# Cosformer attention and a binary feed-forward layer on one core: q kept in SBUF in place of a round trip through DRAM, and a new order around the step to attention

## Chip, core and metric

One core of a Trainium2 chip. The time is the device time of one execution in microseconds, the median of several. Matrix products run on TensorE (PE), elementwise work on VectorE (DVE), ScalarE (ACT) and GpSimd (POOL); SyncE (SP) issues most transfers. TensorE has two clock levels, 1.2 and 2.4 GHz; the profile gives the granted clock as a share of the higher.

## The reference

x is 2 sequences of 4096 tokens with 256 features, in fp32; 16 heads of 16.

```
a = layernorm(x)
q = relu(a Wq + bq);  k = relu(a Wk + bk);  v = a Wv + bv            # per head, 16 wide
q_, k_ = [q sin, q cos], [k sin, k cos]                              # by position in the sequence
kv = sum over tokens of k_ (x) v;  z = 1 / max(q_ . sum k_, 1e-4)
x = x + layernorm((q_ kv * z) Wo + bo)
h = [y, -y], y = layernorm(x)
h = 2 relu(s0 h K0);  h = 2 relu(s1 h K1);  h = s2 h K2              # K: +1 or -1; 512->1024->1024->256
x = x + layernorm(h)
```

Since kv is a sum over the whole sequence, no attention of a sequence can start before all its keys are done.

## The kernel before

The tokens are cut into 16 chunks of 512 (NB = 8 per sequence, NCH = 16 in all). A chunk is held as 128 partitions x 4 tokens x 256 features. Products keep fp32 precision by splitting an operand into a high and a low part: ScalarE writes the high part from PSUM, VectorE the low one (`split_x`, `split_att`, `split_x2`, `hidden`), and TensorE multiplies the pairs.

Every engine's program is written out by hand, and semaphores alone tie them. The stages, by TensorE's program:

- Projection of the chunks 0 to 7 (`project`): k and v (`project_kv`, four tiles), q (`project_q`), transposes of the next normalised chunk (`transpose_x`, line 433), then the sums of keys by values of the chunk before (`sums`, line 470). Line 415 is the helper through which nearly all matmuls go, line 499 is the attention's product.
- The step to attention, written out: `close_acc`, head matrices on VectorE, `attend(0)`, projection of chunks 8 to 11 mixed with attention and output projection (`project_o`) of chunks 0 to 2 and the first feed-forward chunk. `idle_products(12)` are matmuls with zeros in front of `project_o(0)`.
- `both(f)`, five times (f = 1 to 5): the feed-forward of chunk f, output projection and attention of the following ones and a projection of chunk f + 10.
- `ff_at(f)` for the rest of the chunks, without projections, and an end.

q of a chunk takes this way. ScalarE puts relu(q + bias) into `q_st` (`keep_q`, line 809, two head halves). SP stores it to DRAM in two transfers (`store_q`, line 332, cut so that each group of 16 rows is stored twice), and the next `keep_q` waits until both have landed. `load_rows` (lines 318 to 326) later loads the position rows, waits for the stores of that chunk and loads the two halves of `q_dup` (128 partitions, each head twice, for sin and cos). GpSimd (`q_even`, line 1520) and VectorE (`q_odd`, line 1159) multiply `q_dup` by the position rows into `qsc`, of which there are two buffers up to chunk 3, and `attend` reads that. x has one buffer, `xa`: `load_x(a)` (line 316) waits until the chunk before it is normalised (`s_xn`). The residual input and x1 share `x1n`: `store_x1(c)` (line 343), then `load_xr(c+1)` (line 338), which waits for the store to have landed; GpSimd adds into it (`add_x`, line 1527). SP's program is one queue:

```
load_x(2); store_q(0); load_rows(0); load_xr(0)                # then load_x(3) ...
```

After `attend`, ScalarE copies the even heads' numerators to `num_e` (`keep_even`, line 814), VectorE folds the denominators (`den`) and merges the numerators to `att` (`merge`, line 1178, which reads `num_e` and frees the PSUM banks `wp` and `yp` that TensorE waits for by `s_nm`), takes one reciprocal of 128 x 512 (`invert`, line 1187), spreads it (`spread`) and multiplies (`quotients`). In `both`, ScalarE normalises the output projection (`norm(ln_o, ...)`, line 792) and then runs `keep_even`.

Of the kernel before, what the change touches and what calls it, by code (L numbers as in the profile page):

```python
# [34 lines left out]
F32 = mybir.dt.float32  # L35
# [52 lines left out]
def build(nc, x, wq_t, wkv_t, wo_t, bq, bkv, bo, k0, k1, k2, scales, rows_d, cols_d, ident_d, mask_d, out):  # L88
    ctx = ExitStack()
    with ctx:  # L90
# [32 lines left out]
        q_st = sb("q_st", [P, KE, CH])  # L123
# [15 lines left out]
        qsc = (sb("qsc0", [P, 2, KE, CH]), sb("qsc1", [P, 2, KE, CH]))  # L139
# [3 lines left out]
        rec = sb("rec", [P, KE, CH])  # L143
# [5 lines left out]
        q_rows = nc.dram_tensor("q_rows", [NCH, 2 * P, KE * CH], F32, kind="Internal").ap()  # L149
        raw = qsc[0][:].rearrange("p s h c -> p (s h) c")  # L150
# [5 lines left out]
        h2_lo = sb("h2_lo", [P, KF, CH], F16)  # L156
        fo = sb("fo", [P, T, E])
# [60 lines left out]
        s_x0 = (sem("x0_low_loaded"), sem("x0_high_loaded"))  # L218
        s_xa = sem("xa_loaded")
# [32 lines left out]
        s_qst = sem("q_stored")  # L252
# [30 lines left out]
        def side(c):  # L283

            return c % 2 if isinstance(c, int) and c < 4 else 1

        def attended(c):

            return c - 1 if isinstance(c, int) and c < 4 else c
# [16 lines left out]

        FIRST_LOADS, SCALE_LOADS, LATE_LOADS = 4, 4, 5
# [4 lines left out]
        def _(sp):  # L312
            def load_x(a):
                src = pick(x_c, a)
                sp.wait_ge(s_xn, a * T)
                sp.dma_start(xa[:].rearrange("p t e -> p (t e)"), src).then_inc(s_xa, 16)

            def load_rows(c):
# [4 lines left out]
                rows_c = pick(q_rows, c).rearrange("(g e r) f -> e g r f", e=2, r=PW)  # L323
                sp.wait_ge(s_qst, c * 32 + 32)
                for e in range(2):
                    sp.dma_start(q_dup[:, e].rearrange("p k c -> p (k c)"), rows_c[e]).then_inc(s_qd, 16)

            def store_q(a):
                rows_a = pick(q_rows, a).rearrange("(m t r) f -> t m r f", t=2, r=HD)
                sp.wait_ge(s_q, a * KE + KE)  # L330
                for t in range(2):
                    sp.dma_start(rows_a[t], q_st[:].rearrange("p k c -> p (k c)")).then_inc(s_qst, 16)
# [19 lines left out]
            sp.dma_start(x_1[:].rearrange("p t e -> p (t e)"), x_c[1]).then_inc(s_xa, 16)  # L352
# [5 lines left out]
            for n in range(3):  # L358
                sp.dma_start(sv[:, n:n + 1], scales[n].to_broadcast([P, 1]),
                             allow_slow_non_contiguous=True).then_inc(s_scales, 16)  # L360
            sp.dma_start(k0_u8.bitcast(U32), k0.rearrange("(k p) f -> p k f", p=P)).then_inc(s_late, 16)
# [5 lines left out]
            load_x(2)  # L367
            store_q(0)
            load_rows(0)
            load_xr(0)  # L370
            for a in range(3, 6):
                load_x(a)
                store_q(a - 2)
            load_rows(1)
            for a in range(6, NB + 2):
                load_x(a)
                store_q(a - 2)
            load_rows(2)
            load_x(NB + 2)
            store_q(NB)  # L380
            store_x1(0)
            load_xr(1)
            store_q(NB + 1)
            load_rows(3)
            load_x(NB + 3)
            store_q(NB + 2)
            with sp.Fori(1, NB - 3) as f:
                load_x(f + (NB + 3))
                load_rows(f + 3)
                store_x1(f)  # L390
                load_xr(f + 1)
                store_q(f + (NB + 2))
            f = NB - 3
            load_rows(f + 3)
            store_x1(f)
            load_xr(f + 1)
            store_q(f + (NB + 2))
            with sp.Fori(NB - 2, NCH - 3) as f:
                load_rows(f + 3)
# [13 lines left out]
        def _(pe):  # L413
# [220 lines left out]
            idle_products(12, ffp[0])  # L634
# [147 lines left out]
        def _(act):  # L782
# [21 lines left out]
            def keep_q(a, banks=wp):  # L804
                for h in range(KE):
                    act.wait_ge(s_qp, a * KE + h + 1)
                    if h == 0:
                        after(act, s_qst, a * 32)
                    nc.scalar.activation(q_st[:, h, :], banks[h][:], ACT.Relu, bias=bq_col[:, h:h + 1]).then_inc(s_q, 1)  # L809

            def keep_even(c):
                act.wait_ge(s_atp, c + 1)
# [66 lines left out]
            keep_q(0)  # L879
# [5 lines left out]
            def project(a):  # L885
# [6 lines left out]
                keep_q(a)  # L892
# [11 lines left out]
            keep_q(a)  # L904
# [729 lines left out]
```

## Time and profile before

| | us |
|---|---|
| median of 3 runs | 977.24 (976.89 to 977.67) |
| the profiled execution | 979.44 |
| its span, first to last instruction | 977.8 |
| TensorE busy | 937.5 |
| TensorE's weight loads busy | 557.2 |
| VectorE busy | 645.4 |
| ScalarE busy | 440.7 |
| GpSimd busy | 100.5 |
| DMA | 74.65 MB, 76 GB/s over the span |

TensorE is busy nearly throughout, so the reading goes to where it is not: its waits, the chain that ended last in those stretches, and then the queue that the chain leads to. A busy TensorE at a lower granted clock is slower too.

### The profile page before, as it was taken

The numbers are of one execution on the slowest core, as the hardware profiler recorded it, in microseconds if no ns is written. First come the engines' busy times: TensorE is split into PE (matmuls) and PEld (weight loads), VectorE is DVE, ScalarE is ACT, GpSimd is POOL, SyncE is SP. The second block draws the span as 40 slices with busy tenths as digits, with TensorE's granted clock in tenths as the row PEclk, the third lists the DMA queues.
The fourth block names the chain that finished last, engine by engine and source line by source line (L and its number), as shares of the span: only waits on it lengthen the run. The fifth ranks groups of instructions, "written<-read, shape, count | busy, mean of one in ns | idle before, by whom it ended". The sixth has DMA issues, their size and how long they took to land.

```text
span 977.8 us, 17531 instructions
## 1 busy us (share of the span) xinstructions
PE 937.5 (96%) x6389; PEld 557.2 (57%) x6389; DVE 645.4 (66%) x1508; ACT 440.7 (45%) x876; POOL 100.5 (10%) x126
## 2 busy tenths in 40 slices
PE   9586998999999999999999999999999999999997
PEld 6465765575565656556564555555556464655544
DVE  7385789856675866767667676767585858575333
ACT  5374755554545444545434343444443434344232
POOL 0101011202002020110202020202020202011000
PEclk9888999999999999999999999999999999999999
DMA  7444442133050321403223122121213041111010
GB/s 242 138 141 140 141 144 94 70 93 93 1 161 23 109 73 37 145 0 116 45 80 84 74 45 75 43 97 21 97 21 106 12 118 43 21 43 22 1 22 22
DMA packets 25445, 74.65 MB, mean 76 GB/s; under 512 B 3904, under 2 KB 6720, under 8 KB 25408
## 3 DMA queue, kind: packets, MB, share of 16 engines
q1 hardware_dynamic: 23248, 66.30, 20.5%
q0 software_dynamic: 2160, 7.87, 5.1%
q8 instruction: 22, 0.36, 0.2%
q14 instruction: 15, 0.12, 0.0%
HBM read 41.13 MB, written 33.03 MB: 76 GB/s over the span
## 4 chain that ended last, share of the span: by engine, by line
PE 85%; DMA 5%; DVE 4%; ACT 4%; issue 1%; POOL 0%; SPq 0%; ACTq 0%; DVEq 0%; POOLq 0%
PE ffp L415 36%; PE wp L415 17%; PE acc L415 15%; PE yp L415 12%; DMA xa<-x 4%; PE acc L470 2%; PE wp L519 1%; PE wp L433 1%; ACT ob L792 1%; PE yp L499 1%; DMA q_rows<-q_st 1%; DVE ln_a_stats L1049 1%; ACT xn L792 1%; DVE att L1178 1%; ACT q_st L809 1%
## 5 line engine op out<-in xcount | busy, mean ns | idle before, releaser
L415 PE MATMUL ffp<-h_hi,w 128*128 128x512 f16 x704 | 267.3, 380 | 0.0
L415 PE MATMUL ffp<-h_lo,w 128*128 128x512 f16 x704 | 266.8, 379 | 0.0
L1044 DVE SCALAR_TENSOR_TENSOR h_lo<-ffp,h_hi 128x512 f16<-128x512 f32 x152 | 104.0, 688 | 145.6 <-ACT h_hi L849 145.4
L849 ACT ACTIVATE h_hi<-ffp 128x512 f16<-128x512 f32 x152 | 90.2, 593 | 170.5 <-PE ffp L415 170.4
L415 PE MATMUL acc<-h_hi,w 128*128 128x512 f16 x320 | 121.4, 379 | 0.0
L415 PE MATMUL acc<-h_lo,w 128*128 128x512 f16 x320 | 121.3, 379 | 0.0
L415 PEld LDWEIGHTS ffp<-h_hi,w 128*128 128x128 f16 x704 | 68.8, 98 | 88.9 <-issue 11.2
L415 PEld LDWEIGHTS ffp<-h_lo,w 128*128 128x128 f16 x704 | 69.0, 98 | 77.2
L415 PE MATMUL yp<-w,h_hi 128*128 128x256 f16 x496 | 110.4, 273 | 0.0
L415 PE MATMUL yp<-w,h_lo 128*128 128x256 f16 x496 | 110.2, 272 | 0.0
L1533 POOL DMA_DIRECT2D out<-fo x15 | 13.4, 892 | 562.6 <-ACT fo L855 526.4
L833 ACT ACTIVATE v_f<-kv,pos_cols 128x264 f32<-128x264 f32 x112 | 49.1, 509 | 34.5 <-DVE kv L1102 34.2
L1527 POOL TENSOR_TENSOR x1n<-ob,x1n 128x256 f32<-128x256 f32 x64 | 44.5, 719 | 139.7 <-ACT ob L792 139.7
L415 PEld LDWEIGHTS acc<-h_hi,w 128*128 128x128 f16 x320 | 31.3, 98 | 42.4 <-issue 6.7
L415 PEld LDWEIGHTS yp<-w,h_hi 128*128 128x128 f16 x496 | 48.5, 98 | 9.6 <-DVE h_lo L1044 2.5
L1187 DVE RECIPROCAL den<-den 128x512 f32<-128x512 f32 x16 | 53.6, 3349 | 0.1
L415 PEld LDWEIGHTS yp<-w,h_lo 128*128 128x128 f16 x496 | 48.6, 98 | 7.0
L415 PEld LDWEIGHTS acc<-h_lo,w 128*128 128x128 f16 x320 | 31.3, 98 | 35.9
L1044 DVE SCALAR_TENSOR_TENSOR h_lo<-acc,h_hi 128x512 f16<-128x512 f32 x40 | 27.5, 688 | 36.0 <-ACT h_hi L849 35.1
L415 PE MATMUL ffp<-x_hi,w 128*128 128x512 f16 x128 | 48.7, 380 | 1.3 <-DVE h_lo L1044 0.9
L1520 POOL TENSOR_TENSOR qsc<-q_dup,pos_rows 128x512 f32<-128x512 f32 x32 | 40.1, 1275 | 90.3 <-DMA q_dup<-q_rows 86.7
L415 PE MATMUL wp<-x_hi,w 128*128 128x512 f16 x128 | 48.5, 379 | 0.0
(245 smaller groups left out, 1679.8 us busy)
## 6 DMA issues: line engine op xcount, KB each, us to landing
q_rows<-q_st SPq DMA_DIRECT2D x32, 512.0 KB
q_dup<-q_rows SPq DMA_DIRECT2D x32, 512.0 KB
x1n<-x SPq DMA_DIRECT2D x16, 512.0 KB, 3.4
out<-x1n SPq DMA_DIRECT2D x15, 512.0 KB, 14.0
out<-fo POOLq DMA_DIRECT2D x15, 512.0 KB, 5.5
xa<-x SPq DMA_DIRECT2D x14, 512.0 KB, 7.6
pos_rows<-pos_rows_in SPq DMA_DIRECT2D x16, 256.0 KB, 8.7
h_hi<-k SPq DMA_DIRECT2D x2, 512.0 KB, 8.1
```

The source lines that it names most:

```text
L415: return nc.tensor.matmul(dst, lhs, rhs, start=start, stop=stop)
L433: last = nc.tensor.transpose(banks[h][:, t * P:(t + 1) * P], xn[:, t, h * P:(h + 1) * P], ident[:])
L470: last = nc.tensor.matmul(acc[u // (P // PW)][r, 0:2 * VW], k_f[:, t, u * PW:(u + 1) * PW], v_f[:, t, u].rearrange("p s c -> p (s c)"), st ...
L499: last = nc.tensor.matmul(bank_d[cols:cols + PW, :], hm[rows:rows + PW, d // 2, d % 2, :], qsc[side(c)][rows:rows + PW, d // 2, d % 2, :], ...
L792: nc.scalar.activation(dst[:, t, :], src[:, t, :], ACT.Identity, bias=ln.nmr[:, t:t + 1], scale=ln.rstd[:, t:t + 1]).then_inc(done, 1)
L833: nc.scalar.activation(v_f[:, t, :, s, :], kv[:, t, NP:2 * NP, :], ACT.Copy, scale=at).then_inc(s_vs, 1)
L849: nc.scalar.activation(dst, hidden_bank(n, second)[:], ACT.Relu).then_inc(s_hh, 1)
L1044: return nc.vector.scalar_tensor_tensor(out=dst, in0=src, scalar=scalar, in1=hi, op0=sign_op, op1=ALU.subtract)
L1187: nc.vector.reciprocal(den[:], den[:]).then_inc(s_rden, 1)
L1520: nc.gpsimd.tensor_tensor(qsc[side(c)][:, 0, h, :], q_dup[:, 0, h, :], pos_rows[:], ALU.mult).then_inc(s_qs, 1)
L1527: nc.gpsimd.tensor_tensor(x1n[:, t, :], ob[:, t, :], x1n[:, t, :], ALU.add).then_inc(s_x1n, 1)
L1533: pool.dma_start(dst, fo[:].rearrange("p t e -> p (t e)"), accum_op=ALU.add).then_inc(s_free, 16)
```

## The change

- `q_st` is replaced by `q_all`, one tensor for 8 chunks, into which `keep_q(a, pos)` writes slot pos = a mod 8. The DRAM tensor, `store_q` and the wait for its landing are gone. `load_rows` copies q from `q_all` to `q_dup` by 16 transfers, of 16 partitions x 2 x 512 elements (64 KB) each.
- To make room, `qsc0` (and the staged weights `raw`) lie in `h2_lo` and serve chunk 0 only; all others use `qsc1`, so `q_even(2)` and `q_odd(2)` wait for `attend(1)`. `rec` is `num_e`; so `keep_even` waits for the quotients before.
- SP: `load_x(2)` stands ahead of the feed-forward weights and waits for chunk 0's normalisation only (chunk 1 has its own buffer and now its own semaphore `s_xb`).
- Step to attention: 5 idle products for 12; ScalarE takes `split_att(0)` between the two halves of `keep_q(NB)`; the reciprocal is two halves, in chunk 1 placed after the hidden tiles 0 and 5; `q_odd(2)` ahead of the wait for it; `scale_v` and `relu_k` of chunk 9 and the parts of `merge(2)` take other places.
- `both`: `keep_even(c + 1)` ahead of the normalisation.

```diff
-        q_st = sb("q_st", [P, KE, CH])
+        q_all = sb("q_all", [P, KE, L])
...
+        qsc1 = sb("qsc1", [P, 2, KE, CH])
...
+        rec = num_e
...
+        qsc0 = h2_lo[:].bitcast(F32).rearrange("p k c -> p (k c)")
...
-            return c % 2 if isinstance(c, int) and c < 4 else 1
+            return 0 if isinstance(c, int) and c == 0 else 1
...
-            return c - 1 if isinstance(c, int) and c < 4 else c
+            return 0 if isinstance(c, int) and c < 2 else c
...
-                sp.wait_ge(s_xn, a * T)
+                sp.wait_ge(s_xn, T if isinstance(a, int) and a == 2 else a * T)
...
-            def load_rows(c):
+            def load_rows(c, pos):
...
-                rows_c = pick(q_rows, c).rearrange("(g e r) f -> e g r f", e=2, r=PW)
-                sp.wait_ge(s_qst, c * 32 + 32)
-                for e in range(2):
-                    sp.dma_start(q_dup[:, e].rearrange("p k c -> p (k c)"), rows_c[e]).then_inc(s_qd, 16)
-
-            def store_q(a):
-                rows_a = pick(q_rows, a).rearrange("(m t r) f -> t m r f", t=2, r=HD)
-                sp.wait_ge(s_q, a * KE + KE)
-                for t in range(2):
-                    sp.dma_start(rows_a[t], q_st[:].rearrange("p k c -> p (k c)")).then_inc(s_qst, 16)
+                sp.wait_ge(s_q, c * KE + KE)
+                for g in range(P // PW):
+                    for e in range(2):
+                        for t in range(2):
+                            r, n = g * PW + t * HD, g * PW + e * HD
+                            sp.dma_start(q_dup[r:r + HD, e], q_all[n:n + HD, :, bass.ds(pos * CH, CH)]).then_inc(s_qd, 16)
...
+            load_x(2)
             sp.dma_start(k0_u8.bitcast(U32), k0.rearrange("(k p) f -> p k f", p=P)).then_inc(s_late, 16)
...
-            idle_products(12, ffp[0])
+            idle_products(5, ffp[0])
...
             def keep_even(c):
+                after(act, s_att, c * KE)
                 act.wait_ge(s_atp, c + 1)
...
-            keep_q(NB, ffp)
-            split_x(NB + 1)
+            keep_q(NB, 0, ffp, (0,))
             split_att(0, 0)
             split_att(0, 1)
+            keep_q(NB, 0, ffp, (1,))
+            split_x(NB + 1)
...
-            for t in range(T):
-                scale_v(NB + 1, t, 1, 1)
             split_att(1, 0)
             split_att(1, 1)
+            scale_v(NB + 1, 0, 1, 1)
+            scale_v(NB + 1, 1, 1, 1)
             hidden(0, 9)
             keep_even(2)
+            scale_v(NB + 1, 2, 1, 1)
+            scale_v(NB + 1, 3, 1, 1)
...
+                keep_even(c + 1)
                 norm(ln_o, c, ob, ob, s_on)
-                keep_even(c + 1)
...
+            def invert(c, parts=(0, 1)):
                 dve.wait_ge(s_den, c * G + G)
-                nc.vector.reciprocal(den[:], den[:]).then_inc(s_rden, 1)
+                for i in parts:
+                    m = slice(i * CH // 2, (i + 1) * CH // 2)
+                    nc.vector.reciprocal(den[:, m], den[:, m]).then_inc(s_rden, 1)
...
-            invert(1)
             for n in range(0, 8):
                 hidden(0, n)
-            dve.wait_ge(s_rden, 2)
+                if n in (0, 5):
+                    invert(1, (n // 5,))
+            q_odd(2)
+            dve.wait_ge(s_rden, 2 * 2)
             spread()
-            q_odd(2)
             quotients(1)
             hidden(0, 8)
-            split_att(1, 0)
             dve.wait_ge(s_kr, (NB + 1) * T)
             for t in range(T):
                 relu_k(NB + 1, t, 1)
+            split_att(1, 0)
             split_att(1, 1)
+            odd_den(2, 0)
             hidden(0, 9)
             dve.wait_ge(s_atl, 2 * KE)
-            merge(2)
+            merge_num(2, 0)
+            odd_den(2, 1)
+            merge_num(2, 1)
             even_den(2)
```

## Rows read from the trace of the kernel before

**Rows 1.** The page: TensorE's busy time, its 40 slices and its granted clock.
```profile
PE 937.5 (96%) x6389; PEld 557.2 (57%) x6389; DVE 645.4 (66%) x1508; ACT 440.7 (45%) x876; POOL 100.5 (10%) x126
...
PE   9586998999999999999999999999999999999997
...
PEclk9888999999999999999999999999999999999999
```

**Rows 2.** TensorE's waits: line waited for, total us, times, longest us.
```profile
PE wp L433 <- ACT q_st L809: 22.2, 4, 14.1
PE wp L415 <- DVE att L1178: 5.2, 6, 1.7
```

**Rows 3.** Chain that ended last, first 200 us: start us, us, what.
```profile
18.01 8.74 DMA q_rows<-q_st
...
28.58 17.82 DMA xa<-x
...
73.02 14.81 DMA xa<-x
```

**Rows 4.** Timeline of SP's queue, early: start us, us of issue, transfer, count.
```profile
17.16 1.48 SPq L332 DMA_DIRECT2D q_rows<-q_st  x2
```

**Rows 5.** Timeline of GpSimd, early; in brackets its idle time before.
```profile
44.06 2.48 POOL L1520 TENSOR_TENSOR qsc<-q_dup,pos_rows 128x512 f32<-128x512 f32 x2 [27.14 <-DMA q_dup<-q_rows]
```

**Rows 6.** DMA view of 640 to 700 us, 40 slices: busy tenths of 16 engines.
```profile
DMA  0547222222118009910000000000000033822222
```

**Rows 7.** Timeline of TensorE: starts of chunks 1 and 2, transposes after two stalls.
```profile
19.51 0.39 PE L415 MATMUL ffp<-wkv_hi,att_hi 128*128 128x512 f32 x1
...
30.45 0.50 PE L415 MATMUL ffp<-wkv_hi,xt_hi 128*128 128x512 f32 x1
...
53.14 1.97 PE L433 MATMUL wp<-ident,xn 128*128 128x128 f32 x8 [14.06 <-ACT q_st L809]
...
94.57 1.96 PE L433 MATMUL wp<-ident,xn 128*128 128x128 f32 x8 [7.50 <-ACT q_st L809]
```

**Rows 8.** Windows: busy (count) PE, PEld, DVE, ACT, POOL, clock, DMA.
```profile
38.60:53.10 14.50, 0.48 (x3) 0.04 (x1) 6.54 (x20) 4.38 (x9) 2.48 (x2) 0.63 0.27 105
...
98.40:110.00 11.60, 11.60 (x113) 9.49 (x109) 8.51 (x23) 7.49 (x17) 0.00 (x0) 0.91 0.45 138
```

**Rows 9.** The page, DMA issues: engine, count, KB each, median us to landing.
```profile
x1n<-x SPq DMA_DIRECT2D x16, 512.0 KB, 3.4
...
out<-x1n SPq DMA_DIRECT2D x4, 128.0 KB, 1.9
```

**Rows 10.** Chain that ended last, the step to attention.
```profile
138.86 1.31 DVE att_lo L1202 x2
...
147.25 2.84 POOL x1n L1527 x4
...
157.78 3.35 DVE den L1187
...
177.91 0.67 DVE att L1178
```

**Rows 11.** Timeline of ScalarE in `both`, f = 1.
```profile
295.91 2.06 ACT L792 ACTIVATE ob<-ob,ln_o_nmr,ln_o_rstd 128x256 f32<-128x256 f32 x4
297.88 1.24 ACT L814 ACTIVATE num_e<-yp,mask 128x512 f32<-128x512 f32 x2
```

**Rows 12.** Timeline of VectorE in `both`, f = 1.
```profile
296.65 0.74 DVE L1174 TENSOR_SCALAR den<-wp,mask 128x512 f32<-128x512 f32 x1
298.58 0.75 DVE L1178 SCALAR_TENSOR_TENSOR att<-wp,mask,num_e 128x512 f32<-128x512 f32 x1 [1.18 <-ACT num_e L814]
```

**Rows 13.** Timeline of SP's queue in `both` and in the last loop.
```profile
332.28 2.30 SPq L326 DMA_DIRECT2D q_dup<-q_rows  x2
...
641.82 1.33 SPq L326 DMA_DIRECT2D q_dup<-q_rows  x2
```

**Rows 14.** Timeline of GpSimd in the last loop.
```profile
669.01 2.77 POOL L1527 TENSOR_TENSOR x1n<-ob,x1n 128x256 f32<-128x256 f32 x4 [6.97 <-ACT ob L792]
```

## What the change will do to the time

> **What bounds the kernel now.** The page first: TensorE (PE) is busy for 96% of the span, and its slices are nines from the tenth on; only the first nine, some 220 us, hold gaps and a granted clock under full [rows 1]. So there are 40 us of idle to be had, nearly all early. Its waits say which: 22.2 us before the transposes of line 433, released by q_st, in four pieces (14.1 the longest), and 5.2 us before the matmuls that reuse bank wp, released by the merge of the attention (line 1178), in six pieces, one of 1.7 and so five of 0.7 [rows 2]. The chain of waits shows what is behind the first: not q_st but the DMA of the next x chunk, x(3). It is issued at 28.58 and takes 17.82 us, and SP issued it that late because its queue stood waiting for q's store to DRAM, 8.74 us. At 73.02 x(6) takes 14.81 us likewise [rows 3]. GpSimd shows why x is slow: it gets the two q_dup loads, issued from 26.75 (18.01 + 8.74), at 44.06 [rows 5]. That is 1 MB in 17.3 us, and x(3) is queued behind it. In the last loop, where such a load runs alone, slice after slice has only 2 tenths of the DMA engines busy [rows 6]: the transfer is narrow. After the two stalls (14.06 and 7.50 us) PE does eight transposes in 1.97 and 1.96 us [rows 7], at the lower of its two levels (1.2 of 2.4 GHz): the window of the stall has a granted clock of 0.63, and even the one from 98.4 on, with PE wholly busy, 0.91 [rows 8].
>
> A word on that narrowness. The Trainium skill ("DMA: Bandwidth & Descriptors", section "Why a DMA increments its semaphore by 16 and not by 1") says that a DMA runs on the largest number of engines up to 16 that divides the slowest dimension of both sides; for these loads, whose DRAM side begins with 4 groups, that is 4. By this rule, the trace agrees (2 of 10 busy is 3 to 4 of 16), and a copy of 16 partitions would run on all 16.
>
> **Stage 1, projection of chunks 0 to 7.** Removed per chunk: two stores, the wait for their landing, two loads. Added: 16 issues on SP of 64 KB each, for chunk 0 ahead of x(3), for chunk 1 ahead of x(6). load_x(2) goes out earlier, which gains nothing: VectorE was busy until it took x(2), with no wait. What is an issue worth? 0.74 us (half of 1.48) for the first stores of q [rows 4], 0.67 in the last loop, 1.15 in `both`, where the rings were full (half of 1.33 and of 2.30) [rows 13]; x loads take 0.3 to 0.4. I take 0.6, between the plain load and the first stores, since these copies have two dimensions a side. Then, for x(3): q(0) is kept at 17.2; 16 x 0.6 = 9.6 makes 26.8; the residual's load 0.5; x(3) is issued at about 27.8. One 512 KB load lands in 3.4 us [rows 9], two behind each other in about 5: 32.8 where it was 46.4 (28.58 + 17.82). From there to PE's transposes the trace needs 53.14 - 46.40 = 6.7: they start at 39.5. PE ran out of work 14.06 before 53.14, at 39.1. The stall shrinks from 14.06 to 0.4.
>
> Unhindered, PE goes from chunk to chunk in 30.45 - 19.51 = 10.9 us [rows 7]; a load of 3.4 and the 6.7 of the chain fit. For x(6), load_rows(1) gives SP 9.6 us and 0.4 to 2.4 for the position rows between two x loads 10.9 apart: late by 1 us at most, with a margin of 0.8. The stall of 7.50 goes. The low clock goes with the stalls: 0.9 us at each of the two transposes, as much at the sums behind the second, 0.6 at those behind the first, and 0.09 x 11.6 = 1.0 in the window after: 4.3. Sum: 13.7 + 7.5 + 4.3 = 25.5, less 2 for what may be left of either stall: **-23.5**. What hides the new issues is that SP has nothing else to do in those 10 us; without that cover each 0.1 us an issue costs 1.6 us twice. Bounds: at 0.35 an issue -26; at 1.15 both x loads are 8.8 us later, stalls of 9.2 and 8 come back, and -7 is left.
>
> No row shows a copy of 16 partitions in flight. The nearest are the four 128 KB stores at the end, 1.9 us from issue to landing, and 3.4 us for 512 KB [rows 9]: a price between a share of the bandwidth, 3.4/8 = 0.4 us for 64 KB, and the whole 1.9 if they run one by one. I take 0.4 to 0.6, the pace of the issues, because the 512 KB loads of the start, issued 0.5 us apart, land about 5 us after issue each, so they overlap.
>
> The Trainium skill ("SBUF — State Buffer", section "Door 1: The DMA port swizzle") has 16 adjacent partitions reach 4 of 16 ports at 104 GB/s. An estimate by that page is 0.63 us for 64 KB, 10 us a chunk: the sum would be the same within 1 us. No run here shows it yet.
>
> **Stage 2, the step to attention.** att_lo(0) ends at 140.17 (138.86 + 1.31) [rows 10] and releases project_o(0), because on ScalarE q and x stood before att_hi. Now att_hi follows the quotients, and 5 idle products stand where 12 did: project_o starts at about 139.5, -0.7. The reciprocal of 3.35 us at 157.78 made PE wait 1.0 us for the first hidden tiles; in halves it costs 0.3 there and 0.4 before layer 1, so little. But merge(2), for which PE waits till 178.58 (177.91 + 0.67) [rows 10], now has relu_k and half of scale_v out of the chain: about -0.9. Together **-1.6**. Against: q_even(2), 2.5 us on GpSimd (as the one at 44.06), has to wait for attend(1), since one buffer is gone, and stands ahead of add_x(0), which starts at 147.25. attend(1) ends at 144.6, so q_even(2) ends at 147.1, just free; if not, up to 2.5 us come onto the path, as VectorE, ScalarE and PE wait for x1. Range -3 to +1.5.
>
> **Stage 3, `both`, five iterations.** ScalarE runs the normalisation, 2.06 us, and then keep_even, 1.24 [rows 11]; VectorE waits 1.18 for it [rows 12] and PE 0.7 for VectorE [rows 2]. With keep_even first, the merge is 1.2 us sooner: the 0.7 goes, and PE has no other wait in these iterations. What is late next? The attention is there at 296.65, so the normalisation starts at 297.9, 2 us later. GpSimd's additions (2.77 us, as at 669.01 [rows 14]) then end near 301.4, when VectorE, ahead by 1.2, comes for them: nothing lost. **-3.5**, bounds -3.5 and 0. keep_even's new wait, for the quotients of the chunk before (rec shares num_e), was met half an iteration ago.
>
> **The last loop** has no idle on PE. SP: 16 issues from 641.82 at 0.7 [rows 13] end at 653; the store (3.5) and the load of the residual (3.4) land by 660, and GpSimd wants it at 669.01 [rows 14]. In `both` the margin is of the same size. Nothing changes up to 1.2 us an issue. **0.**
>
> **Sum.** 23.5 + 1.6 + 3.5 = 28.6; the profiled execution's 979.44 becomes 950.8. The runs' median is 2.2 lower than that execution: 948.6, called **949.0**.
>
> **Rivals.** (1) Copies or issues cost 0.8 to 1.15 us, as at 332.28. The two stalls stay in part, the time is 955 to 965. For: the rings are full of weights at 15 us. Against: every issue of over 0.8 us stands behind a narrow transfer or the weights, and most of these go. Chance 0.22. (2) Slower: the copies run one by one and pay their whole latency. At 1.9 us [rows 9] 16 take 30 us: x(3) comes 7 us later than now, x(6) 12, and in the last loop the residual lands near 679 for 669, 10 us in each of seven rounds, some 8 in each of `both`: about 1100. It decides from 1.45 us a copy: 0.85 x 32 = 27 us, the whole gain. Against it stands the overlap of the first loads. Chance 0.06. The Trainium skill (the page on DMA, section "Rules for kernel authors") speaks for it: it would coalesce small transfers, those under 64 KB being mostly overhead. (3) GpSimd's new wait turns stage 2 against the change: 951 to 954. Chance 0.10. (4) Both stalls and all of stage 2's bound: 943 to 945. Chance 0.05. (5) PE's wait for x was something else's, and nothing changes: 0.02. The forecast itself, 945.5 to 953: 0.55.
>
> The range takes in the forecast, (3) and most of (1): 944 to 963. Differences under 0.2%, 2 us, can't be told from none. Faster 0.92 (all but two), same 0.02, slower 0.06.
>
> **What would show it.** After: no PE wait above 2 us at line 433; x(3) landed near 33 us; closing of the sums near 98 us for 122; SP issues of 0.6; a clock near 1 in the slices 2 to 4; the wait of wp on att gone from `both`. What would make it wrong: issues above 1 us, a wait on line 433 that stays, or a new wait for x1n in the loops.

## The result, and the profile after

The changed kernel takes 950.86 us (median of four runs, 949.32 to 952.25) where the kernel before took 977.45 beside it (976.89 to 977.89): a ratio of 0.9728, with a 95% interval of 0.9711 to 0.9745. The profiled execution took 949.32 us, with a span of 947.6.

The chain of waits cuts the span into four parts, by three of its starts: TensorE closing the sums over the keys and values, the first layer of chunk 1 (the end of the step to attention), and the second closing of sums, behind the rounds of `both`. The table is worked out from these starts, for every kernel of this study whose parts matter (us):

```
kernel                           stage 1   step   both    rest    span
before                             122.1   98.2   276.8   480.7   977.8
after                               97.8   97.2   271.9   480.7   947.6
q path alone                        97.8  100.2   276.8   480.7   955.5
8 wide loads per chunk             108.8  100.1   276.8   480.7   966.4
x loads ahead of q's loads         118.6   96.9   276.8   480.7   973.0
32 copies per chunk                118.0   97.2   271.9   489.6   976.7
q_even(2) behind add_x(0)           98.1   95.3   271.9   480.7   946.0
attention's split late              98.8   98.1   271.9   480.7   949.5
reciprocal whole                    97.9   97.6   271.9   480.7   948.1
values first                        97.5   99.5   271.9   480.7   949.6
before, q_even(2) waits            122.1   98.7   276.7   480.7   978.1
even heads behind the norm         100.0   98.3   276.8   480.7   955.8
best version looked for             97.9   95.3   272.0   480.6   945.8
```

So the change is worth 24.3 us in stage 1, 1.0 in the step, 4.9 in `both` and nothing behind them.

The step needs a table of its own, since TensorE's clock at its beginning moves it: 0.83 or 1.00 granted in the first 10 us after the sums close (windows), and both with one and the same program of the step (before, and the x loads ahead of q's loads). Its three legs are the closing of the sums to the first matmul of project_o, from there to ScalarE's normalisation of x1, and from there to the first layer of chunk 1 (us, from the starts in the timelines):

```
kernel                       clock   to project_o   to norm of x1   to chunk 1
before                       0.83       18.1            11.9           68.2
q path alone                 0.83       18.1            13.8           68.3
8 wide loads per chunk       0.83       18.4            11.8           69.8
x loads ahead of q's loads   1.00       16.6            12.0           68.3
before, q_even(2) waits      1.00       16.7            13.7           68.2
after                        0.83       17.2            13.9           66.2
32 copies per chunk          1.00       17.2            13.9           66.2
q_even(2) behind add_x(0)    0.83       17.1            12.0           66.2
attention's split late       0.83       18.1            13.8           66.2
reciprocal whole             0.83       17.1            13.9           66.5
values first                 1.00       17.2            13.9           68.5
```

The page of the changed kernel: TensorE's busy time, slices and granted clock, and three groups of DMA issues.

```profile
PE 930.0 (98%) x6382; PEld 553.4 (58%) x6382; DVE 652.4 (69%) x1524; ACT 441.0 (47%) x876; POOL 100.9 (11%) x126
...
PE   9999889999999999999999999999999999999997
...
PEclk9999999999999999999999999999999999999999
...
q_dup<-q_all SPq DMA_DIRECT2D x256, 64.0 KB
...
out<-x1n SPq DMA_DIRECT2D x15, 512.0 KB, 2.8
...
xa<-x SPq DMA_DIRECT2D x14, 512.0 KB, 3.4
```

Its waits of TensorE, as in [rows 2]:

```profile
PE wp L509 <- ACT ob L782: 2.0, 1, 2.0
...
PE wp L423 <- ACT q_all L797: 1.8, 2, 1.3
...
PE wp L405 <- DVE att L1173: 0.4, 1, 0.4
```

The holes of [rows 1] are gone, and with them the low clock of the first slices. The transposes (line 433, now 423) wait 1.8 us for 22.2, bank wp 0.4 for 5.2.

SP's queue in stage 1, from its timeline (start us, us of issue, transfer, count):

```profile
17.21 11.44 SPq L330 DMA_DIRECT2D q_dup<-q_all  x16
28.69 0.58 SPq L336 DMA_DIRECT2D x1n<-x  x1
29.32 19.38 SPq L318 DMA_DIRECT2D xa<-x  x3
...
50.17 10.36 SPq L330 DMA_DIRECT2D q_dup<-q_all  x16
```

What waits for it: GpSimd for the copies, VectorE for x(3), and TensorE behind VectorE's and ScalarE's work on x(3) (timelines; idle time before in brackets).

```profile
30.60 2.56 POOL L1526 TENSOR_TENSOR h_lo<-q_dup,pos_rows 128x512 f32<-128x512 f32 x2 [14.20 <-DMA q_dup<-q_all]
```
```profile
33.49 1.41 DVE L1042 BATCH_NORM_STATS2 ln_a_stats<-xa 128x6 f32<-128x256 f32 x4 [2.46 <-DMA xa<-x]
```
```profile
40.40 1.09 PE L423 MATMUL wp<-ident,xn 128*128 128x128 f32 x8 [1.28 <-ACT q_all L797]
```

Chunk 0's q is on all its partitions at 30.6, two microseconds behind the last issue, where it was there at 44.06 [rows 5]. x(3) leaves at 29.32, no sooner than the 28.58 of before, but it is there at 33.5 for 46.4 [rows 3]: 4.2 us under way for 17.8. The stall of 14.06 is 1.28 [rows 7]. At x(6) there is none.

### The profile page after: what moved, and what is told of

The parts are those of the page before. It is cut to its first block, busy times and chain, and to the rows that moved or that the text cites. A ratio compares the mean times of both kernels' runs of the same rounds, so it can differ in the third digit from the quotient of the medians.

```text
span 947.6 us, 17768 instructions
## 1 busy us (share of the span) xinstructions
PE 930.0 (98%) x6382; PEld 553.4 (58%) x6382; DVE 652.4 (69%) x1524; ACT 441.0 (47%) x876; POOL 100.9 (11%) x126
## 4 chain that ended last, share of the span: by engine, by line
PE 90%; DVE 6%; ACT 1%; SPq 1%; DMA 1%; issue 1%; ACTq 0%; DVEq 0%
PE ffp L405 39%; PE wp L405 17%; PE acc L405 15%; PE yp L405 13%; PE acc L460 2%; PE wp L509 1%; PE yp L489 1%; PE wp L423 1%; SPq L330 1%; DMA xa<-x 1%; DVE den L1189 1%; DVE h_lo L1037 1%; DVE att L1173 0%; ACT xn L782 0%; DVE ln_a_stats L1042 0%
## 5 line engine op out<-in xcount | busy, mean ns | idle before, releaser
L1189 DVE RECIPROCAL den<-den 128x256 f32<-128x256 f32 x32 | 53.9, 1723 | 0.0
L405 PE MATMUL wp<-x_lo,w 128*128 128x512 f16 x128 | 48.5, 379 | 0.0
```

Source lines behind the costliest of these rows:

```text
L405: return nc.tensor.matmul(dst, lhs, rhs, start=start, stop=stop)
L1189: nc.vector.reciprocal(den[:, m], den[:, m]).then_inc(s_rden, 1)
```

## Experiments

### The path of q alone

Everything of the change that deals with q's way, the shared buffers and their waits too, with the orders of before: SP's order, ScalarE's and VectorE's in the step, the normalisation ahead of the even heads.

```diff
@@ in the kernel before
-    rows_c = pick(q_rows, c).rearrange("(g e r) f -> e g r f", e=2, r=PW)
-    sp.wait_ge(s_qst, c * 32 + 32)
...
+    sp.dma_start(q_dup[r:r + HD, e], q_all[n:n + HD, :, bass.ds(pos * CH, CH)]).then_inc(s_qd, 16)
...
@@ attended(c), which GpSimd and VectorE wait for before they write qsc
-    return c - 1 if isinstance(c, int) and c < 4 else c
+    return 0 if isinstance(c, int) and c < 2 else c
```

> The kernel before with the path of q alone changed (q_all, 16 copies a chunk, the buffers that make room for it, q_even(2) waiting for attend(1)); the order of the step to attention, of ScalarE in both and the place of load_x(2) stay. My theory (the wait of x(3) and x(6) behind q's transfers carries the gain): the sums close near 98 us for 122.1, both keeps its 58.3 us a round, and the step to attention is 1 to 2 us longer than before because q_even(2) now runs on GpSimd beside small VectorE operations. Time about 954 (951 to 957). Rival (much of the 27 us is owed to the new orders): 960 or more.

Measured: 957.84 us, ratio 0.9799 (0.9783 to 0.9815). Stage 1 ends at 97.8, as in the changed kernel: the earlier load of x(2) is worth nothing, and the path of q is all of stage 1's gain. `both` is at its 276.8 of before. But the step is 2.0 us longer than before. GpSimd and VectorE show why; first GpSimd's timeline in this kernel:

```profile
120.48 2.55 POOL L1509 TENSOR_TENSOR qsc<-q_dup,pos_rows 128x512 f32<-128x512 f32 x2 [22.29 <-PE acc L488]
124.97 2.81 POOL L1516 TENSOR_TENSOR x1n<-ob,x1n 128x256 f32<-128x256 f32 x4 [1.93 <-ACT ob L781]
```

and the chain of waits (start us, us, what):

```profile
120.64 1.16 DVE ln_o_d L1044
...
121.87 1.20 DVE ln_o_d L1047
```

GpSimd is free 1.9 us before the addition wants it, so it isn't its queue that costs. Two operations of VectorE on 128x4 elements take over 1.1 us each, on the path, while q_even(2) runs. It is the step's second leg that grew, 11.9 to 13.8.

### Wide loads, q still through DRAM

The kernel before, with each load of q_dup cut into four of 32 rows: the same bytes, on more DMA engines.

```diff
@@ load_rows of the kernel before
 for e in range(2):
-    sp.dma_start(q_dup[:, e].rearrange("p k c -> p (k c)"), rows_c[e]).then_inc(s_qd, 16)
+    for g in range(P // PW):
+        sp.dma_start(q_dup[g * PW:(g + 1) * PW, e].rearrange("p k c -> p (k c)"),
+                     rows_c[e, g]).then_inc(s_qd, 16)
```

> The kernel before with its two q_dup loads per chunk cut into eight of 32 rows (8 issues for 2), so that the slowest dimension of a load is 32 in place of 4; the same bytes over DRAM, the stores and the wait for them stay. Theory (the loads are slow because they run on 4 of 16 DMA engines): a chunk's q_dup loads land in some 5 us in place of 17, the stall ahead of the transposes of chunk 3 shrinks from 14.1 to about 6 (the wait for the store and 3.6 us more of issues remain), that of chunk 6 from 7.5 to about 1, time about 961 (957 to 966). Rival (the round trip over DRAM itself is slow, 100 GB/s whatever the shape): no change of either stall, 977 or above by the added issues.

Measured: 964.78, ratio 0.9864 (0.9848 to 0.9881). SP's timeline, then GpSimd's:

```profile
28.10 3.59 SPq L327 DMA_DIRECT2D q_dup<-q_rows  x8
```
```profile
34.84 2.52 POOL L1522 TENSOR_TENSOR qsc<-q_dup,pos_rows 128x512 f32<-128x512 f32 x2 [18.16 <-DMA q_dup<-q_rows]
```

The same 1 MB lands in 6.7 us (34.84 - 28.10) where two loads took 17.3 [rows 5], and stage 1 gives 13.3 us of its 24.3. The narrow transfer was over half of the fault. What is left of it, 11.0 us, comes with the way through DRAM, as the path of q alone has none of it: the stores, the wait for them, the loads. No run parts these. One thing to see is that x(3) leaves 2.9 us later than in the changed kernel, at 32.20 for 29.32 (SP's timeline). The profiled execution, 968.15, is also the slowest of its four by 3.3 (the others took 964.68 to 964.85), so 13.3 may be too little.

### The order alone

The kernel before with x(3) and x(6) issued ahead of the loads of q.

```diff
@@ SP's queue of the kernel before
-load_rows(0)
-load_xr(0)
 for a in range(3, 6):
     load_x(a)
     store_q(a - 2)
...
+    if a == 3:
+        load_rows(0)
+        load_xr(0)
...
+    if a == 6:
+        load_rows(1)
```

> The kernel before with SP's order alone changed: load_rows(0) and the load of the residual behind load_x(3) and store_q(1), load_rows(1) behind load_x(6). Theory (narrow loads of q block whatever x load comes next): x(3) and x(6) land in time, but x(4) and x(7) now stand behind the q_dup loads and are 4 to 6 us late each; time about 965 (961 to 969). Rival (it was the order only, and q's path need not be changed): both stalls go and nothing takes their place, 953 to 956.

Measured: 975.50, ratio 0.9987 (0.9976 to 0.9998), ten us short of what was expected. Its chain of waits:

```profile
37.24 16.70 DMA xa<-x
...
81.08 15.15 DMA xa<-x
```

and its waits of TensorE:

```profile
PE wp L432 <- ACT q_st L808: 18.7, 4, 8.2
```

The stall moves on by one chunk. x(4) and x(7) now stand behind the narrow loads and take 16.7 and 15.2 us as x(3) and x(6) did. The expectation had them 4 to 6 us late each; TensorE stalls 7.78 and 8.17 for them, and 2.19 for x(3) (its timeline). All that is won is 18.7 us of waits for 22.2. Neither order hides a load of q that takes over 10.9 us, a chunk's time, as the next x has to follow it.

### Twice the issues

The changed kernel with each copy cut in two: 32 issues of 32 KB per chunk.

```diff
@@ load_rows of the changed kernel
-sp.dma_start(q_dup[r:r + HD, e], q_all[n:n + HD, :, bass.ds(pos * CH, CH)]).then_inc(s_qd, 16)
+for k in range(KE):
+    sp.dma_start(q_dup[r:r + HD, e, k], q_all[n:n + HD, k, bass.ds(pos * CH, CH)]).then_inc(s_qd, 16)
```

> The changed kernel with each copy cut in two (32 issues of 32 KB a chunk). Theory (SP's issue time, 0.65 us each, is the price of the copies and is hidden only just ahead of x(3) and x(6)): SP is 10 us later at both, a stall of some 9 to 11 us before chunk 3 and of 7 to 8 before chunk 6 comes back, with 2 to 4 us of low clock; the loops hide it, the last one with nothing to spare. Time about 971 (967 to 976). Rival (bytes in flight are the price): issues of half the size take half the time in the rings, and the time stays within 3 us of 950.9.

Measured: 979.59, ratio 1.0014 (1.0004 to 1.0023): the whole gain is gone. Stage 1 is 20.2 us longer, as expected. What was missed is the last part, 8.9 us longer. SP's timeline in the last loop, then GpSimd's:

```profile
635.49 22.20 SPq L331 DMA_DIRECT2D q_dup<-q_all  x32
...
660.96 0.34 SPq L337 DMA_DIRECT2D x1n<-x  x1
```
```profile
664.46 2.78 POOL L1534 TENSOR_TENSOR x1n<-ob,x1n 128x256 f32<-128x256 f32 x4 [9.61 <-DMA x1n<-x]
```

A half of a copy has the same price as a whole one, 22.20/32 = 0.69 us: SP is paid per issue. It isn't the DMA engines that hold it up: in stretches of such copies alone they are busy for 61% with 64 KB (660 to 669 us of the changed kernel) and for 22% with 32 KB (640 to 656 here). With 22 us of issues the residual's load goes out so late that GpSimd waits for it and no longer for ScalarE, and six rounds take 48.0 to 48.3 us for 46.7.

The changed kernel shows how near this was. The same views of it:

```profile
658.37 11.04 SPq L330 DMA_DIRECT2D q_dup<-q_all  x16
...
672.72 0.34 SPq L336 DMA_DIRECT2D x1n<-x  x1
```
```profile
685.58 2.77 POOL L1533 TENSOR_TENSOR x1n<-ob,x1n 128x256 f32<-128x256 f32 x4 [6.97 <-ACT ob L782]
```

The residual leaves at 672.72 and lands 3.3 later, 9.5 before GpSimd takes it. 11.2 us more of copies (22.20 - 11.04) overrun that by 1.6, which is the price of a round just measured (48.3 - 46.7).

### The even heads behind the normalisation

```diff
@@ ScalarE in both, the changed kernel
-keep_even(c + 1)
 norm(ln_o, c, ob, ob, s_on)
+keep_even(c + 1)
```

> The changed kernel with keep_even back behind the normalisation in both. Theory (the merge's wait for num_e is what stops PE once a round): PE's wait of 0.7 us on bank wp comes back and each of the five rounds is 58.2 to 58.3 us for 57.3, the time 4.8 us up, 955.7. Rival (the rounds got shorter because SP and q's path are freer): no change from 950.9.

Measured: 955.89, ratio 0.977 (0.9752 to 0.9788); `both` is back at 276.8 us, and the wait too. Its waits of TensorE:

```profile
PE wp L405 <- DVE att L1173: 3.9, 6, 0.7
```

So this exchange of two lines carries all of stage 3, `both`. (The profiled execution, 957.55, is the slowest of its five, and the 2.3 us more in stage 1 and the 1.1 in the step are its own: by the medians the run is 5.0 above the changed kernel, near the 4.9 of `both`.) It is 4.9 us where the five waits add up to 3.5. In the changed kernel ScalarE and VectorE stand thus (timelines, one round):

```profile
270.38 1.26 ACT L804 ACTIVATE num_e<-yp,mask 128x512 f32<-128x512 f32 x2 [0.62 <-PE wp L489]
271.54 2.07 ACT L782 ACTIVATE ob<-ob,ln_o_nmr,ln_o_rstd 128x256 f32<-128x256 f32 x4
```
```profile
271.11 0.75 DVE L1173 SCALAR_TENSOR_TENSOR att<-wp,mask,num_e 128x512 f32<-128x512 f32 x1
```

VectorE's 1.18 of idle [rows 12] is gone. The matmuls of the kernel before show why it counts more than it says (timeline of TensorE, one round):

```profile
299.63 0.38 PE L415 MATMUL ffp<-h_lo,w 128*128 128x512 f16 x1
300.70 0.50 PE L415 MATMUL wp<-wkv_hi,xt_hi 128*128 128x512 f32 x1 [0.69 <-DVE att L1178]
301.04 0.39 PE L415 MATMUL wp<-wkv_lo,xt_hi 128*128 128x512 f32 x1
```

The last one ahead of the wait starts at 299.63 and the first behind it at 300.70, 1.07 later; the trace puts 0.69 of that down as idle, since it counts from the modelled end of a matmul, 0.38 behind its start. In a full pipe the next one starts after 0.22 to 0.24. So 0.83 was lost there, and the matmul behind it took 0.34 to the next for 0.23: 0.94 in all, and five times that is 4.7.

### q_even(2) where VectorE doesn't need the port

The first experiment had shown two tiny operations of VectorE held up beside q_even(2). Here it goes behind add_x(0), and waits for VectorE's statistics of x1.

```diff
@@ GpSimd, the changed kernel
-q_even(2)
 add_x(0)
+pool.wait_ge(ln_2.s_nmr, 1)
+q_even(2)
```

> The changed kernel with q_even(2) on GpSimd moved from ahead of add_x(0) to behind it, waiting for the second norm's shift. Theory (two small VectorE operations with both inputs in SBUF stood still while GpSimd's two products ran, 1.16 and 1.26 us for 0.16): they take 0.16 again, ln_o's variance is ready 2.1 us sooner, PE's wait before the transposes of x2(0) shrinks from 2.0 to near 0, time 1.5 to 2.1 us down, 949. Rival (the operations waited for something else, such as their own input): they stay at 1.2 us and the time is the same.

Measured: 947.81 (947.63 to 949.8), ratio 0.9694 (0.9675 to 0.9714): the step is 1.9 us shorter, and its second leg is back at 12.0. VectorE and GpSimd in the changed kernel:

```profile
119.70 1.16 DVE L1048 TENSOR_TENSOR ln_o_d<-ln_o_stats 128x4 f32<-128x4 f32 x1
120.78 0.15 DVE L1049 TENSOR_TENSOR ln_o_d<-ln_o_stats 128x4 f32<-128x4 f32 x1
120.86 1.26 DVE L1051 TENSOR_TENSOR ln_o_d<-ln_o_stats 128x4 f32<-128x4 f32 x1
```
```profile
119.55 2.55 POOL L1526 TENSOR_TENSOR qsc<-q_dup,pos_rows 128x512 f32<-128x512 f32 x2 [21.38 <-PE acc L489]
```

and in this one:

```profile
119.98 0.17 DVE L1048 TENSOR_TENSOR ln_o_d<-ln_o_stats 128x4 f32<-128x4 f32 x1
120.07 0.16 DVE L1049 TENSOR_TENSOR ln_o_d<-ln_o_stats 128x4 f32<-128x4 f32 x1
120.14 0.16 DVE L1051 TENSOR_TENSOR ln_o_d<-ln_o_stats 128x4 f32<-128x4 f32 x1
```

In the changed kernel GpSimd does two operations of 1.28 us, from 119.55 to 120.83 and to 122.1. VectorE's first ends at 120.86 and its third at 122.12: each is over when an operation of GpSimd is. The one between them, of 0.15, starts at 120.78, where one operation of GpSimd ends and the next begins, and isn't held up. Apart from GpSimd's they take 0.17 and 0.16, and the 2.1 us are gone from the operations, 1.9 of them from the path. TensorE's wait for x1, which was expected to go nearly to nothing, went only from 2.0 to 1.4 (waits, line 509). The Trainium skill ("SBUF — State Buffer", section "🔬 SBUF: two separate sides") calls the port that these two engines share an exclusive lock, which an operation of VectorE with two SBUF inputs contends for with one of GpSimd that reads SBUF, the other fully blocked; the trace agrees, and the rule would have given this result as a rival: an operation of 0.16 us lasts until one of 1.28 is over.

The same thing happens in `both` of the changed kernel, once in each of the five rounds. One of them, on VectorE and on GpSimd:

```profile
276.64 1.25 DVE L1049 TENSOR_TENSOR ln_d<-ln_stats 128x4 f32<-128x4 f32 x1
```
```profile
275.37 2.51 POOL L1526 TENSOR_TENSOR qsc<-q_dup,pos_rows 128x512 f32<-128x512 f32 x2 [0.34 <-POOL x1n L1533]
```

Here it costs nothing: the list of TensorE's waits has none between 196 and 467 us. With the even heads behind the normalisation VectorE comes for the statistics 4.3 us after GpSimd's start (282.07 for 277.74) and meets nothing, and yet the rounds are longer. What an operation held up is worth depends on whether it lies on the path.

### The wait alone, in the kernel before

```diff
@@ GpSimd, the kernel before
+pool.wait_ge(s_atp, 2)
 q_even(2)
 add_x(0)
```

> The kernel before with one wait added: GpSimd starts q_even(2) after attend(1), as in the changed kernel; all else, both qsc buffers too, stays. Theory (GpSimd's products and VectorE operations with two inputs in SBUF exclude each other): the two operations of ln_o at 144.9 and 145.1 take 1.2 us in place of 0.16, the step to attention is 1.3 to 2.1 us longer, the time 978.8 to 979.6 beside a kernel before of 977.5. Rival (the wait itself costs nothing, since q_even(2) is done when add_x(0) wants GpSimd): no change.

Measured: 979.45 (twelve runs, 977.58 to 982.46), ratio 1.0013 (1.0003 to 1.0023). VectorE's timeline:

```profile
143.45 1.07 DVE L1055 TENSOR_TENSOR ln_o_d<-ln_o_stats 128x4 f32<-128x4 f32 x1
...
144.51 1.26 DVE L1058 TENSOR_TENSOR ln_o_d<-ln_o_stats 128x4 f32<-128x4 f32 x1
```

That is 1.4 above the kernel before beside it (978.08), as expected. The second leg is 13.7 us for 11.9, with nothing changed but the place in time of q_even(2). The whole step is only 0.5 longer, because in this execution TensorE's clock was full at its beginning and project_o started 1.4 earlier (16.7 for 18.1). Against the execution with the x loads ahead, whose step has the program of before and whose clock was full too, the step is 1.7 longer (98.7 for 96.9).

### Three orders of the step, undone one by one

The q path alone has a step of 100.2 us, the changed kernel 97.2, both at the clock of 0.83: the orders are worth 3.0 there, 0.9 in the first leg and 2.1 in the third. First the early split of the attention, with the 12 idle products:

```diff
@@ the changed kernel
-idle_products(5, ffp[0])
+idle_products(12, ffp[0])
...
-keep_q(NB, 0, ffp, (0,))
+keep_q(NB, 0, ffp)
+split_x(NB + 1)
 split_att(0, 0)
 split_att(0, 1)
-keep_q(NB, 0, ffp, (1,))
-split_x(NB + 1)
```

> The changed kernel with 12 idle products again and, on ScalarE, both halves of keep_q(8) and split_x(9) ahead of split_att(0). Theory: project_o(0) starts 0.7 to 1.0 us later and all of the step follows: 0.7 to 1 us up, 951.7. Rival (PE has slack there, it waits 2.0 us later on for x2): no change.

Measured: 951.16 (949.43 to 952.28), ratio 0.9718 (0.9698 to 0.9738). The first leg is 0.9 longer in this execution, yet the medians differ by 0.3, less than the runs scatter. The table has a likely reason: with the order of before this leg is 18.1 us at the low clock (18.4 once) and 16.6 to 16.7 at the full one, with the new order 17.1 to 17.2 at both. So the early split, together with the 5 idle products, wins 0.9 where the clock is low and loses 0.5 where it is full. That this is what evens out the medians is not shown, as only the profiled executions tell their clock in this stretch. TensorE's timeline in the changed kernel shows what bounds it now:

```profile
114.03 1.25 PE L405 MATMUL ffp<-zero_w 128*128 128x512 f16 x5 [1.02 <-ACT q_all L797]
```

The five idle products wait for q's second half, which ScalarE now keeps behind the split; at the full clock (values first) this wait is 2.26.

Second, the halved reciprocal:

```diff
@@ VectorE, the changed kernel
+invert(1)
 for n in range(0, 8):
     hidden(0, n)
-    if n in (0, 5):
-        invert(1, (n // 5,))
```

> The changed kernel with both halves of the reciprocal of chunk 1 back ahead of hidden tile 0; merge(2), relu_k, scale_v stay in their new places. Theory (of the 3 us that the orders of the step give, the halves give little on PE): the wait of about 1 us ahead of hidden tile 4 comes back in place of 0.2 and of the waits before layer 1, and the time rises by 0 to 0.7 us, 950.9 to 951.6. Rival (the halves carry the step's gain): 1.5 us or more up, 952.4.

Measured: 950.28 (949.74 to 950.81), ratio 0.9713 (0.97 to 0.9725): no difference in the runs, 0.3 us in the third leg. Its waits of TensorE have the wait for the first hidden tiles again:

```profile
PE ffp L405 <- DVE h_lo L1037: 0.9, 1, 0.9
```

Third, the values and the first half of the split ahead again, and the merge of chunk 2 in one piece:

```diff
@@ ScalarE and VectorE, the changed kernel
+for t in range(T):
+    scale_v(NB + 1, t, 1, 1)
 split_att(1, 0)
 split_att(1, 1)
-scale_v(NB + 1, 0, 1, 1)
-scale_v(NB + 1, 1, 1, 1)
 hidden(0, 9)
 keep_even(2)
-scale_v(NB + 1, 2, 1, 1)
-scale_v(NB + 1, 3, 1, 1)
...
+split_att(1, 0)
 for t in range(T):
     relu_k(NB + 1, t, 1)
-split_att(1, 0)
 split_att(1, 1)
-odd_den(2, 0)
 hidden(0, 9)
...
-merge_num(2, 0)
-odd_den(2, 1)
-merge_num(2, 1)
+merge(2)
```

> The changed kernel with one of the three order changes of the step to attention undone: on ScalarE all four scalings of v (scale_v of chunk 9) stand again ahead of the attention's split (split_att(1)) and of keep_even(2), and on VectorE the first half of split_att(1) stands again ahead of relu_k, and the merge of chunk 2 is again one piece behind hidden(0, 9). Whole-step budget by stages of the profiled executions: the orders of the step are worth 3.0 us against the q path alone, of which the earlier attention split of chunk 0 has shown 0.9 and the halved reciprocal 0.4. Theory: the rest, 1.7 us, hangs on this order, because attention 2's denominators and values stand behind it in the chain (den and att at 149.96 to 153.2, then PE's wp matmuls at 153.3). Expected: the matmuls that reuse wp start 1.2 to 2.0 later than 153.3 while the first hidden tile stays at 135.6, the step is 97.2 + 1.7 = 98.9 us, `both` stays at 271.9 us, and the time is 952.5, from 951.8 to 953. Rival, that the three orders are worth something only together (each hides behind the others): under 0.7 us, 950.5 to 951.5, and the step stays within 0.7 of 97.2.

Measured: 952.85 (951.27 to 953.91), ratio 0.9747 (0.9734 to 0.976), the third leg 2.3 us longer. Its waits of TensorE:

```profile
PE wp L405 <- DVE att L1171: 1.7, 1, 1.7
```

This wait, 1.3 above the 0.4 of the changed kernel, belongs to the order. The other 1.0 of the leg does not: this execution had a granted clock of 0.83 between 127.5 and 137.5, and the first eight matmuls of chunk 0's first layer took 2.77 us from start to start (133.79 to 136.56) where those of the changed kernel took 1.73 (133.94 to 135.67). The ratio's interval overlaps that of the changed kernel, so it is the profile that bears the 1.3, with the 1.0 told apart by this reading and not by a run. With the reciprocal's 0.3 it makes 1.6 of the third leg's 2.1.

### The best version looked for

The changed kernel with q_even(2) late and x(3) ahead of the 16 copies of chunk 0.

```diff
@@ SP's queue, the changed kernel (GpSimd as in the experiment with q_even(2))
-load_rows(0, 0)
-load_xr(0)
 for a in range(3, 6):
     load_x(a)
+    if a == 3:
+        load_rows(0, 0)
+        load_xr(0)
```

> As the run with q_even(2) later, and x(3) issued ahead of the 16 copies of chunk 0. Theory: the wait of 1.28 us before the transposes of chunk 3 goes, since x(3) lands near 31 us, and the copies, done near 40, are still in time for chunk 0's q products near 45 and for x(4): 1.3 us under the run before it, about 947.5. Rival (x(4) now stands behind the copies): the wait moves to chunk 4, same time as the run before it.

Measured: 947.90 (947.03 to 948.54), ratio 0.9686 (0.9668 to 0.9705), the same as with q_even(2) alone. VectorE's timeline:

```profile
44.66 1.41 DVE L1043 BATCH_NORM_STATS2 ln_a_stats<-xa 128x6 f32<-128x256 f32 x4 [3.06 <-DMA xa<-x]
```

Now x(4) is behind the copies, as x(4) was behind the narrow loads in the experiment on the order, and chunk 4 waits for what chunk 3 no longer does: 1.39 us before the transposes at 51.37. The 1.3 us hoped for did not come. Both versions with q_even(2) late are 3 us faster than the changed kernel by the medians, 1.6 and 1.8 by the spans of the profiled executions (947.6 less 946.0 and 945.8).

## Why the prediction was right, and where it was not

**The time.** 949.0 was forecast, from 944 to 963, and 950.86 came. The sum of the terms was 28.6 us and the profiled executions differ by 30.1 (979.44 - 949.32): stage 1 and `both` gave 0.8 and 1.4 more than their terms, the step 0.6 less. Against that, the correction of 2.2 from the profiled execution to the median did not carry over. The profiled execution of before was slower than its runs, that of after is the fastest of its four. By medians the change gave 26.6. That 949.0 lies so near is therefore in part luck.

**Stage 1: -23.5 forecast, -24.3 measured,** and for the reason given, the loads ahead of x. The other delay that was read, SP waiting for q's store before it issued x(3), is gone too, but the 16 issues take up what it gave: x(3) leaves 0.7 us later than before, and what shrank is its time under way. What stood wrong in the sizes is small: an issue costs 0.65 to 0.72 here and not 0.6 (11.44 and 10.36 for 16), so x(3) left at 29.32 for 27.8, landed at 33.5 for 32.8, and the transposes began at 40.4 for 39.5. A stall of 1.28 is left where 0.4 was worked out; the 2 us set aside for such a rest covered it. That x(2)'s earlier load gains nothing was right (the q path alone). 20.0 of the 24.3 are waits of TensorE that are gone: 20.4 from the transposes' wait for q_st (22.2 - 1.8), less 0.4, as their wait for xn grew from 0.2 to 0.6. What is left over is 4.3, as much as was worked out for the low clock, and the granted clock is 1.00 now in the windows that hold the former stalls.

```profile
28.60:53.10 24.50, 23.07 (x276) 18.67 (x279) 17.87 (x48) 17.00 (x37) 2.56 (x2) 1.00 0.35 109
53.10:74.00 20.90, 20.66 (x192) 16.71 (x188) 18.30 (x46) 15.31 (x34) 2.52 (x2) 1.00 0.41 93
```

(Windows of the changed kernel, columns as in [rows 8].) The step "x is slow because the loads ahead of it are narrow" holds by the wide loads, 6.7 us for 17.3.

**The step to attention: -1.6 forecast, -1.0 measured,** near only since two errors had opposite signs. The orders were taken at 0.7 + 0.9 and gave 3.0: the first leg's 0.9 was well read, though only for the low clock in which the execution of before stood, and the third leg's 2.1 was read as 0.9. The step that failed is "q_even(2) ends at 147.1, just free", which puts its price at nothing. GpSimd's queue was looked at, and it was free, by 1.9 us. What was not looked at is the engine beside it: q_even(2) moved into the time of VectorE's statistics and held them up, 1.9 us on the path. Rival (3) had the right operation and a bound that holds this price, "up to 2.5 us", by the wrong mechanism, lateness of add_x(0).

**`both`: -3.5 forecast, -4.9 measured.** The mechanism was right (the exchange undone brings all of it back), the term was read too low: 0.7 of idle at five places, where each is a loss of 0.94 to 0.97. The bound, "the 0.7 goes", was no bound.

**The last loop: 0 forecast, 0 measured,** and the margin that was worked out holds: a residual that lands 9.5 us early allows (11.04 + 9.5)/16 = 1.28 us an issue, for 1.2 in the text.

**The rivals.** (1) fell with 0.65 to 0.77 an issue over all chunks of the changed kernel. That the rings were full where an issue was dearer is an inference of the prediction; the traces show durations alone. (2), slower by copies that cost more, is not what the changed kernel does. The run with 32 issues gives it the price, 22 us a chunk, and the time comes back at the places that it named: stage 1 and the residual's load. Its point lies somewhat lower than 1.45 us a copy: at 21.09/16 = 1.32 in stage 1 and 22.20/16 = 1.39 in the loops the time was already that of before, since the loops pay from 1.28 on. Where the Trainium skill ("DMA: Bandwidth & Descriptors", section "Rules for kernel authors") would coalesce small transfers, the runs say for these 64 KB ones: eight transfers of 128 KB gave 964.8 and sixteen of 64 KB 957.8, as these need no way through DRAM, but in the changed kernel thirty-two of 32 KB lose it all (979.6). The estimate from the 104 GB/s of 16 partitions (0.63 us a copy, the Trainium skill, "SBUF — State Buffer", section "Door 1: The DMA port swizzle") lands on the measured pace, yet halved copies keep the pace at half the bytes: here it is the issue that sets it. (4) and (5) had no part.

**What stays open.** 0.5 us of the step's third leg, and why TensorE's clock at its beginning is 0.83 in some executions and 1.00 in others. So a single profiled execution can't tell which of two orders of the first leg is better. Nor is it shown which part of the way through DRAM makes up the 11.0 us that wide loads leave.

## What to carry to other kernels

A DMA that waits in a queue is charged with all that stands ahead of it: read the width and the duration of the transfer in front first, and mend that, since here a new order only passed the stall to the next load. When an operation is moved to a free engine's queue, look also at what its neighbour does in that time, down to its smallest operations on the path. A price per issue is a price for every queue round: work out how many issues the next transfer's margin allows, here 1.28 us each for sixteen.

## What the runs showed of the hardware

A tensor_tensor of VectorE on 128x4 elements from SBUF takes 0.16 us. One that began while GpSimd ran a tensor_tensor from SBUF (1.28 us for 128x512) ended when GpSimd's did, after 1.07 to 1.27 us where it began near GpSimd's start and 0.33 where it began near its end (193.89 in the kernel before). None in the thirteen traces of this study began and ended inside one of GpSimd's. A copy from SBUF to SBUF took SP 0.63 to 0.77 us to issue whether it held 64 KB or 32 KB, while a load of 512 KB took 0.33 to 0.58 in the changed kernel. Two loads whose DRAM side begins with 4 groups of rows took 17.3 us for 1 MB, eight loads of 32 rows 6.7. A recorded idle of 0.69 us on TensorE stood for a loss of 0.94, as an idle time is counted from a matmul's modelled end.
